# Attention of the second batch and the feed-forward of two chunks written as joint units, with the high parts of the products rounded by VectorE

## The chip, the core and the metric

The program runs on one core of a Trainium2 chip. The metric is the device time of one execution in microseconds (us). The core has five engines with a queue each: PE (TensorE, the matrix engine), DVE (VectorE), ACT (ScalarE, which evaluates functions such as exp and SiLU), POOL (GpSimd) and SP (SyncE, which issues the transfers). Each engine works its own queue in order; semaphores order them against each other.

## The reference

Two layers, each an attention and a feed-forward, with a layer norm over the sum of input and output. The change is in the second layer, whose two parts are:

```python
# hidden_states: (B, 1024, 128), B = 2; 16 heads of 8
qk = hidden_states @ qk_w.T + qk_b
v = hidden_states @ v_w.T + v_b
scores = jnp.einsum('bhqd,bhkd->bhqk', qkh, qkh) / math.sqrt(DH)
scores = scores + _ialsh_mask(qkh, hash_a)
probs = jax.nn.softmax(scores, axis=-1)
ctx = jnp.einsum('bhqk,bhkd->bhqd', probs, vh)
...
def expert_step(acc, w):            # 8 experts, 128 -> 512 -> 128
    wg, wu, wd = w
    h = jax.nn.silu(x @ wg) * (x @ wu)
    return (acc + h @ wd, None)
...
x = _layernorm(x + _L1_attn_ref(x, ...), axis=-1)
x = _layernorm(x + _L1_ffn_ref(x, ...), axis=-1)
```

## The kernel before

The first layer takes some 330 us and is not touched. The second layer is `attend` and then `feed`, both written out engine by engine: each engine's function is a list of instructions in program order, and the waits on semaphores (`wait_ge`) are written by hand. What stands first in an engine's list runs first, and an engine whose next instruction waits does nothing else.

**Attention.** The 16 heads of both batches make 8 groups of 4 heads (`NG`, 4 to a batch, `HG`). A group has two halves of 512 queries and eight tiles of 128 keys, so 16 units, and a batch has 64 (`UPB`). In a unit PE multiplies the scores of 4 heads (L1855, four matmuls of 32 rows, side by side in the array, into two pairs of PSUM banks, a "slot"), ACT takes exp of each pair (L1743, two ACTIVATEs of 128x1024 from PSUM into `ex_scores`), and PE multiplies the exps with the values (L1881, four matmuls of 32 columns that the trace shows as eight) into one PSUM bank, two units behind the scores (`LAG`). PE may write the next scores into three slots (`SLOTS`); `ex_scores` has four buffers (`EXB`). At certain units PE also turns things (transposes through `ident`): the output of a half (L1839), the q and k sides of the next group (L1483). DVE copies them out of PSUM, divides, prepares the next group (`prepare`), and splits one expert's weights a group into a high and a low half-precision part (`split`, L1770 and L1772; SP fetches them, two experts ahead).

**Feed.** The 2048 rows make four chunks of 512, two to a batch. Chunk c needs the whole attention of its rows. A step is one expert's quarter of 128 hidden columns, so a chunk has 32 steps (`STEPS`) and the whole 128. In a step PE makes the gate product from three matmuls (high by high, high by low, low by high parts; L2217), then the up product from three more, then adds the down products of two steps ago to the chunk's sum (L2203, three matmuls). ACT takes SiLU of the gate (L2119) and rounds the previous product's high part to half precision (L2113); DVE multiplies SiLU and up (L2157) and subtracts the high part for the low part (L2150). Gate and up have two PSUM banks each, in turn. A chunk begins with a matmul on the scaled identity (L2186, `begin`) that puts the chunk's input into its sum, and its layer norm is worked out beside the next chunk (`beside`). The middle experts run in loops of the engines (`whole`).

Before the change the lists run: 64 units of batch 0, a branch that rarely computes anything (`rescued`), 64 units of batch 1, then 128 steps. The norm and turn of chunk 0 stand beside the last group of attention.

Of the kernel before, what the change touches and what calls it, by code (L numbers as in the profile page):

```python
# [1430 lines left out]
def sides(nc, g, ctx):  # L1431
# [67 lines left out]
    stage.clear, stage.prepare, stage.take_q, stage.take_k = clear, prepare, take_q, take_k  # L1499
# [175 lines left out]
def attend(nc, g, a, m, ctx, pj, pr, rescued, following):  # L1675
# [18 lines left out]
    EXB = 4  # L1694

# [6 lines left out]
    slot = lambda n: pb[:, 2 * (n % SLOTS):2 * (n % SLOTS) + 2, :]  # L1702
    pv_bank = lambda half: pb[:, 6 + half, :]

# [5 lines left out]
    o_ready = sem("at_o_ready")  # L1710
# [23 lines left out]

    def scalar(act):
        for u in range(B * UPB):
            G, half, kt = of_unit(u)
            for pair in range(PAIRS):
                n = u * PAIRS + pair
                act.wait_ge(s_ready, 2 * (n + 1))  # L1740
                if pair == 0 and u >= EXB:
                    act.wait_ge(pv_done, u - EXB + 1)
                nc.scalar.activation(ex[:, u % EXB, 2 * pair:2 * pair + 2, :], slot(n), ACT.Exp).then_inc(exp_done, 1)  # L1743
# [4 lines left out]
            if G == NG - 1 and half == 0 and kt == 5:  # L1748
                following.take_x(act, 0, pv_bank(1))
# [12 lines left out]

    def vector(dve):
        def take_pv(G, half):
            dve.wait_ge(pv_done, G * UPG + (half + 1) * GT)
            nc.vector.tensor_copy(oT[:, half * CH:(half + 1) * CH], pv_bank(half)).then_inc(oT_ready, 1)

# [13 lines left out]
        def first_half(G):  # L1781
            if G == 0:
                pj.stats(dve, 3)
                pj.norm(dve, 3)
                pj.take_qkv(dve, 2, 0, pv_bank(1))
                pj.take_qkv(dve, 2, 1, pv_bank(1))
            elif G != HG:
                take_pv(G - 1, 1)
                take_out(dve, G - 1, 1, pv_bank(1))
# [9 lines left out]
            if G < NG - 1:  # L1799
                pr.prepare(dve, G + 1)  # L1800
            else:
                following.norm_in_stats(dve, 0)
                following.norm_in(dve, 0)
            split(G)

        def second_half(G):
            take_pv(G, 0)
            take_out(dve, G, 0, pv_bank(0))
            if G < NG - 1:
                take_sides(G + 1)  # L1810
            else:
                following.norm_in_stats(dve, 1)
                following.low_x(dve, 0)
# [5 lines left out]
            if G == 2:  # L1819
                pj.bits_first(dve, 1)  # L1820
                pj.bits_last(dve, 1)

        for G in range(NG):
            first_half(G)
            second_half(G)
            if G == HG - 1:
                take_pv(G, 1)
                take_out(dve, G, 1, pv_bank(1))
                rescued.vector(dve)
        take_pv(NG - 1, 1)  # L1830

    def last_out(dve):
        take_out(dve, NG - 1, 1, pv_bank(1))

    def turn_out(pe, G, half):
        pe.wait_ge(oT_ready, HALVES * G + half + 1)
        for i in range(TPC):
            t = half * TPC + i
            last = nc.tensor.transpose(pv_bank(half)[:, i * P:(i + 1) * P], oT[:, t * P:(t + 1) * P], g.ident[:, :])  # L1839
        last.then_inc(o_turned, 1)  # L1840

    def tensor(pe):
        def scores(u):
            G, half, kt = of_unit(u)
            if kt == 0:
                pe.wait_ge(qT_ready, HALVES * G + half + 1)
            if half == 0 and kt % TPC == 0:
                pe.wait_ge(kT_ready, HALVES * G + kt // TPC + 1)
            if u >= 1:
                pe.wait_ge(exp_done, u * PAIRS - 1)  # L1850
            for pair in range(PAIRS):
                for i in range(2):
                    h = 2 * pair + i
                    part = slice(h * AUG, (h + 1) * AUG)
                    nc.tensor.matmul(slot(u * PAIRS + pair)[:, i, :], kT[part, G % 2, kt * P:(kt + 1) * P],  # L1855
                                     qT[part, G % 2, half * CH:(half + 1) * CH], start=True, stop=True).then_inc(s_ready, 1)

        def bank_free(G, half):
# [11 lines left out]
            if half == 1 and HG <= G < NG - 1:  # L1870
                pe.wait_ge(o_ready, HALVES * G)
            if half == 1 and G == NG - 1:
                pe.wait_ge(following.xh_ready, 1)

        def values(u):
# [4 lines left out]
            for h in range(HPG):  # L1880
                last = nc.tensor.matmul(pv_bank(half)[h * AUG:(h + 1) * AUG, :], va[:, G % 2, kt, h, :], ex[:, u % EXB, h, :],  # L1881
                                        start=(kt == 0), stop=(kt == GT - 1))
            last.then_inc(pv_done, 1)

        def aside(u):
            G, half, kt = of_unit(u)
            if half == 0 and kt == 3 and G not in (0, HG):
                turn_out(pe, G - 1, 1)
# [24 lines left out]
            if G == NG - 1 and half == 0 and kt == 5:  # L1913
                pe.wait_ge(o_ready, HALVES * G)
                following.turn_x(pe, 0, pv_bank(1))
            if half == 1 and kt == 3:
                turn_out(pe, G, 0)
            if half == 1 and G < NG - 1:
# [13 lines left out]
        for b in range(B):  # L1932
            for u in range(b * UPB, (b + 1) * UPB):
                scores(u)
                if u >= b * UPB + LAG:
                    values(u - LAG)
                aside(u)
            for u in range((b + 1) * UPB - LAG, (b + 1) * UPB):
                values(u)
            if b == 0:  # L1940
                turn_out(pe, HG - 1, 1)
                rescued.tensor(pe)

    def turn_last(pe):
        turn_out(pe, NG - 1, 1)
    stage.sync = sync
    stage.gpsimd = gpsimd
    stage.scalar = scalar
    stage.last_out = last_out
    stage.turn_last = turn_last  # L1950
    stage.vector = vector
    stage.tensor = tensor
    return stage


def feed(nc, g, a, m, ctx):
# [10 lines left out]
    LAG = 2  # L1967
    STEPS = E * HC
    silu, h32, hh, hl, sums = m.silu, m.h32, m.hh, m.hl, m.sums
# [8 lines left out]
    pb = g.pb  # L1978
    gate_ps = lambda k: pb[:, 2 * (k % 2), :]
    up_ps = lambda k: pb[:, 2 * (k % 2) + 1, :]  # L1980
    sum_ps = lambda c: pb[:, 4 + c % 2, :]
# [7 lines left out]
    xT_ready = sem("fd_xT_ready")  # L1989
# [4 lines left out]
    silu_ready = sem("fd_silu_ready")  # L1994
    h_ready = sem("fd_h_ready")
# [5 lines left out]
    sums_turned = sem("fd_sums_turned")  # L2001
    out_vare_ready = sem("fd_out_vare_ready")
# [5 lines left out]
    def whole(eng, step, beside):  # L2008

        for c in range(NC):  # L2010
# [24 lines left out]
    def norm_stats(link, mv, of):  # L2035
        for i in range(TPC):
            last = nc.vector.bn_stats(stats[:, i, :], of[:, i * C:(i + 1) * C])  # L2037
        link(last)
        for i in range(TPC):
            last = nc.vector.bn_aggr(mv[:, i, :], stats[:, i, :])  # L2040
        link(last)

    def norm_in_stats(dve, c):
        link = chain(dve, dve_step, steps)
        b, t0, rows = c // CPB, (c % CPB) * TPC, slice(c * TPC, (c + 1) * TPC)
        zc = z[:, c % 2, :]
        link(nc.vector.tensor_tensor(  # L2047
            zc.rearrange("p (t g n) -> p t g n", t=TPC, g=HG),
            g.x0[:, rows, :].rearrange("p t (g n) -> p t g n", g=HG),
            g.ctx[:, b * HG:(b + 1) * HG, t0:t0 + TPC, :, :].rearrange("p g t h d -> p t g (h d)"), ALU.add))  # L2050
        norm_stats(link, mv_in, zc)
        nc.vector.tensor_scalar(vare[:, 0, :], mv_in[:, :, 1], LN_EPS, None, ALU.add).then_inc(in_vare_ready, 1)
# [8 lines left out]
    def low_x(dve, c):  # L2061
        dve.wait_ge(xh_ready, c + 1)
        nc.vector.tensor_tensor(g.xl[:, c * CH:(c + 1) * CH], xT[:, :], g.xh[:, c * CH:(c + 1) * CH],
                                ALU.subtract).then_inc(xl_ready, 1)
# [14 lines left out]
    def gpsimd(pool):  # L2079
# [15 lines left out]
        for c in range(NC):  # L2095
            if c >= 1:
                rsqrt_out(c - 1)
            if c < NC - 2:
                rsqrt_in(c + 2)
        rsqrt_out(NC - 1)  # L2100

    def scalar(act):
        def take_sums(c):
            act.wait_ge(summed, c + 1)
            if c >= 1:
                act.wait_ge(sums_turned, c)
            nc.scalar.activation(sums[:, :], sum_ps(c), ACT.Copy, scale=1.0 / W_SCALE).then_inc(sums_ready, 1)

        def high(n, k):

            act.wait_ge(h_ready, n + 1)
            wait(act, added, n - 2)
            nc.scalar.activation(hh[:, k, :], h32[:, k % 2, :], ACT.Copy).then_inc(hh_ready, 1)  # L2113

        def step(c, e, k):
            n = c * STEPS + e * HC + k
            act.wait_ge(gate_ready, n + 1)
            wait(act, h_ready, n - 1)
            nc.scalar.activation(silu[:, k % 2, :], gate_ps(k), ACT.Silu, scale=1.0 / W_SCALE).then_inc(silu_ready, 1)  # L2119
            if not (isinstance(n, int) and n == 0):  # L2120
                high(n - 1, (k - 1) % HC)
            if c >= 1 and isinstance(e, int) and e == 0 and k == LAG:
                take_sums(c - 1)

# [298 lines left out]
```

## Time and profile before

| what | value |
|---|---|
| median of 3 runs | 853.82 us (848.96 to 853.94) |
| the profiled execution | 851.56 us, of which 850.0 us from its first to its last instruction (the span) |
| PE, ACT, DVE busy, share of the span | 89%, 72%, 63% |
| mean granted clock of PE | 0.968 of full speed |
| first exp of batch 1's attention | 457.37 us |
| first matmul of the feed's first step | 582.48 us |
| end of the span | 850.0 us |

All times in the text count from the start of the span of that one execution. A busy share is an average over stages with different limits: the stage after 582 us is the feed alone, the one from 457 to 581 us the second batch's attention alone.

### The profile page before, as it was taken

What the parts mean: (1) busy time and instruction counts of PE and PEld (TensorE: products, weight loads), DVE (VectorE), ACT (ScalarE), POOL (GpSimd) and SP (SyncE); (2) the same over time, 40 slices, a digit from 0 to 9 for tenths busy, and PEclk for the clock granted to TensorE, in tenths of its full rate; (3) what the DMA queues carried; (4) which work ended last, traced back from release to release, by engine and by line L of the source; (5) the groups of instructions that cost most, each with busy time, mean ns of one, the idle gap of its engine ahead of it and who ended that gap; (6) DMA issues with size and microseconds to landing.
All of it is one profiled execution on the core that took longest, in us unless ns stands there. A gap on an engine that the chain in (4) does not pass through costs nothing.

```text
span 850.0 us, 15240 instructions
## 1 busy us (share of the span) xinstructions
PE 757.6 (89%) x5339; PEld 380.7 (45%) x5339; DVE 532.3 (63%) x1147; ACT 608.5 (72%) x957; POOL 64.6 (8%) x79
## 2 busy tenths in 40 slices
PE   5587868999999898989996989989999999999996
PEld 2365556777776663222222222223444444444442
DVE  4777876777978975443643134235767677776675
ACT  5644546788887866999996999997565555555553
POOL 2533220100101001000000000000000000000000
PEclk9879979999999999999997999999999999999999
DMA  7100000000000002100111010000000000000000
GB/s 238 51 1 1 0 8 1 2 2 2 2 2 2 2 2 76 38 17 22 38 39 39 1 39 1 1 1 1 1 0 2 0 13 1 0 13 1 0 13 13
DMA packets 18107, 14.49 MB, mean 17 GB/s; under 512 B 1093, under 2 KB 14840, under 8 KB 18040
## 3 DMA queue, kind: packets, MB, share of 16 engines
q1 hardware_dynamic: 18040, 13.60, 5.2%
q8 instruction: 42, 0.69, 0.3%
q14 instruction: 25, 0.20, 0.1%
HBM read 12.55 MB, written 1.05 MB: 16 GB/s over the span
## 4 chain that ended last, share of the span: by engine, by line
PE 33%; ACT 14%; issue 10%; DVE 3%; POOL 0%; DVEq 0%; POOLq 0%; ACTq 0%
ACT ex_scores L1743 14%; PE pb L2217 13%; PE pb L2203 7%; PE pb L1881 6%; PE pb L1855 3%; PE pb L1483 2%; DVE fd_hl L2150 1%; PE pb L1839 1%; PE pb L1374 1%; DVE fd_stats L2037 0%; ACT ex_scores L2119 0%; DVE moe L2142 0%; DVE moe L2047 0%; DVE w1l L1772 0%; PE pb L2069 0%
## 5 line engine op out<-in xcount | busy, mean ns | idle before, releaser
L1743 ACT ACTIVATE ex_scores<-pb 128x1024 f32<-128x1024 f32 x256 | 239.1, 1062 | 19.7 <-PE pb L1855 17.6
L2119 ACT ACTIVATE ex_scores<-pb 128x512 f32<-128x512 f32 x128 | 76.4, 597 | 107.2 <-PE pb L2217 107.2
L1881 PE MATMUL pb<-ex_scores,va 128*32 128x512 f32 x1024 | 138.5, 615 | 0.4 <-ACT ex_scores L1743 0.4
L2157 DVE SCALAR_TENSOR_TENSOR ex_scores<-pb,ex_scores 128x512 f32<-128x512 f32 x128 | 88.5, 692 | 74.3 <-PE pb L2217 61.3
L949 ACT ACTIVATE h<-pb,cols 128x512 f32<-128x512 f32 x128 | 89.6, 700 | 34.3 <-issue 17.4
L967 DVE TENSOR_TENSOR hl<-h,hh 128x512 f16<-128x512 f32 x128 | 87.4, 706 | 31.4 <-ACT hh L950 30.4
L2217 PE MATMUL pb<-xh,w1h 128*128 128x512 f16 x256 | 97.0, 379 | 0.0
L2217 PE MATMUL pb<-xl,w1h 128*128 128x512 f16 x256 | 97.0, 379 | 0.0
L2217 PE MATMUL pb<-xh,w1l 128*128 128x512 f16 x256 | 97.0, 379 | 0.0
L1855 PE MATMUL pb<-qT,kT 32*128 32x512 f32 x512 | 66.4, 507 | 29.0 <-ACT ex_scores L1743 21.6
L924 PE MATMUL pb<-w0h,hh 128*128 128x128 f16 x512 | 88.6, 221 | 2.2 <-DVE hl L967 2.2
L950 ACT ACTIVATE hh<-pb,cols 128x512 f16<-128x512 f32 x128 | 90.1, 704 | 0.0
L924 PE MATMUL pb<-w0h,hl 128*128 128x128 f16 x512 | 88.7, 221 | 0.0
L924 PE MATMUL pb<-w0l,hh 128*128 128x128 f16 x512 | 88.6, 221 | 0.0
L2150 DVE TENSOR_TENSOR fd_hl<-ex_scores,fd_hh 128x512 f16<-128x512 f32 x128 | 87.3, 682 | 0.1
L2113 ACT ACTIVATE fd_hh<-ex_scores 128x512 f16<-128x512 f32 x128 | 79.6, 622 | 0.9 <-DVE ex_scores L2157 0.9
L1855 PEld LDWEIGHTS pb<-qT,kT 32*128 32x128 f32 x512 | 25.4, 186 | 107.1 <-ACT ex_scores L1743 82.4
L924 PEld LDWEIGHTS pb<-w0h,hh 128*128 128x128 f16 x512 | 50.5, 99 | 5.5 <-DVE hl L967 2.7
L924 PEld LDWEIGHTS pb<-w0l,hh 128*128 128x128 f16 x512 | 50.5, 99 | 3.0
L2203 PE MATMUL pb<-fd_hh,w1h 128*128 128x512 f16 x128 | 48.7, 380 | 3.5 <-DVE fd_hl L2150 3.1
L924 PEld LDWEIGHTS pb<-w0h,hl 128*128 128x128 f16 x512 | 50.5, 99 | 0.0
L911 PE MATMUL pb<-xh,w0h 128*128 128x512 f16 x128 | 49.1, 383 | 0.3 <-issue 0.3
(266 smaller groups left out, 1078.2 us busy)
## 6 DMA issues: line engine op xcount, KB each, us to landing
raw<-in_L_ffn_w_dram SPq DMA_DIRECT2D x16, 256.0 KB, 5.9
at_raw<-in_L_ffn_Wg_dram SPq DMA_DIRECT2D x8, 256.0 KB, 2.6
at_raw<-in_L_ffn_Wu_dram SPq DMA_DIRECT2D x8, 256.0 KB, 3.0
at_raw<-in_L_ffn_Wd_dram SPq DMA_DIRECT2D x8, 256.0 KB, 3.5
x<-in_L_attn_x_dram SPq DMA_DIRECT2D x4, 256.0 KB, 2.9
out_dram<-moe SPq DMA_DIRECT2D x4, 256.0 KB, 2.3
w_v<-in_L_attn_W_value_dram SPq DMA_DIRECT2D x1, 256.0 KB, 4.4
w_k<-in_L_attn_W_key_dram SPq DMA_DIRECT2D x1, 256.0 KB, 3.9
```

Source lines behind the costliest of these rows:

```text
L924: last = nc.tensor.matmul(out_bank(q)[:, tok], lhs[:, q % 2, k, tok], rhs[:, e, w2], start=(k == 0 and j == 0), stop=(k == HC - 1 and j == 2))
L949: nc.scalar.activation(h32[:, k, :], hid_bank(k), ACT.Relu, scale=1.0 / W_SCALE, bias=b1)
L950: nc.scalar.activation(hh[:, q % 2, k, :], hid_bank(k), ACT.Relu, scale=1.0 / W_SCALE, bias=b1).then_inc(hh_ready, 1)
L967: nc.vector.tensor_tensor(hl[:, q % 2, k, :], h32[:, k, :], hh[:, q % 2, k, :], ALU.subtract).then_inc(hl_ready, 1)
L1743: nc.scalar.activation(ex[:, u % EXB, 2 * pair:2 * pair + 2, :], slot(n), ACT.Exp).then_inc(exp_done, 1)
L1855: nc.tensor.matmul(slot(u * PAIRS + pair)[:, i, :], kT[part, G % 2, kt * P:(kt + 1) * P], qT[part, G % 2, half * CH:(half + 1) * CH], star ...
L1881: last = nc.tensor.matmul(pv_bank(half)[h * AUG:(h + 1) * AUG, :], va[:, G % 2, kt, h, :], ex[:, u % EXB, h, :], start=(kt == 0), stop=(kt ...
L2113: nc.scalar.activation(hh[:, k, :], h32[:, k % 2, :], ACT.Copy).then_inc(hh_ready, 1)
L2150: nc.vector.tensor_tensor(hl[:, k, :], h32[:, k % 2, :], hh[:, k, :], ALU.subtract).then_inc(hl_ready, 1)
L2157: nc.vector.scalar_tensor_tensor(out=h32[:, k % 2, :], in0=up_ps(k), scalar=1.0 / W_SCALE, in1=silu[:, k % 2, :], op0=ALU.mult, op1=ALU.mu ...
L2203: last = nc.tensor.matmul(sum_ps(c), w[:, bass.ds(e, 1), wd], h[:, k, :], start=False, stop=False, skip_group_check=True)
L2217: last = nc.tensor.matmul(ps, lhs[:, bass.ds(e, 1), w], rhs[:, x], start=(i == 0), stop=(i == 2))
```

## The change

Batch 1's 64 units of attention become joint units `w` = 0 to 63. From unit 3 on (`BEGIN`) each carries one step of the feed of batch 0's chunks, n = w - 3, so that 61 of the 128 steps (`JOINT_STEPS`) stand inside the attention and 67 after it. In a joint unit ACT takes exp of the unit's first pair, then SiLU of the step before, then exp of the second pair. PE writes the next unit's first pair of scores, the values of the unit before, whatever is turned there, the second pair of scores, the down products of three steps ago (`LAG` is now 3), gate and up. To make room in PSUM, scores have two slots in place of three, the values one bank, gate and up one bank each, and the gate's bank also takes what is turned. `ex_scores` has three buffers, the fourth holds SiLU and product. In the joint units DVE, no longer ACT, rounds the high part (`round_high`), and also turns out the first chunk's input (`copy_x`, `high_x`). The next group's preparation is cut in five parts over five units (`prepare_part`). All eight experts' weights are split during batch 0's attention, two a group. The first chunk's norm stands ahead of the joint units. The diff, cut to its core:

```diff
+    JOINT_SLOTS = 2
+    JOINT_EXB = 3
+    BEGIN = 3
+    JOINT_STEPS = UPB - BEGIN
...
     def scalar(act):
-        for u in range(B * UPB):
+        for u in range(UPB):
             for pair in range(PAIRS):
...
+                exponential(act, u, pair)
...
+    def joint_scalar(act):
+        for w in range(UPB):
+            n = w - BEGIN - 1
+            exponential(act, UPB + w, 0)
+            if n >= 0:
+                following.silu_of(act, n, n % HC, gate_ps)
+            if n == following.STEPS + following.LAG - 1:
+                following.take_sums(act, 0)
+            exponential(act, UPB + w, 1)
+        following.silu_of(act, JOINT_STEPS - 1, (JOINT_STEPS - 1) % HC, gate_ps)
...
-            split(G)
+            pr.prepare(dve, G + 1)
+            split(2 * G)
...
+            split(2 * G + 1)
...
+    def joint_vector(dve):
+        following.norm_in_stats(dve, 0)
+        following.norm_in(dve, 0)
+        following.copy_x(dve, 0, side_ps)
+        following.high_x(dve, 0)
+        following.low_x(dve, 0)
+        for w in range(UPB):
+            n = w - BEGIN - 1
+            G, at = HG + w // UPG, w % UPG
+            if n >= 0:
+                following.product(dve, n, n % HC, up_ps)
...
+            if n >= 1:
+                following.round_high(dve, n - 1, (n - 1) % HC)
+                following.low(dve, n - 1, (n - 1) % HC)
...
+    def joint_tensor(pe):
+        def next_scores(u, pair):
+            if u == UPB:
+                pe.wait_ge(exp_done, UPB * PAIRS)
+            else:
+                pe.wait_ge(exp_done, u * PAIRS + pair - 1)
+            scores(pe, u, pair)
...
+        for w in range(UPB):
+            n = w - BEGIN
...
+            if w < UPB - 1:
+                next_scores(UPB + w + 1, 0)
+            if w >= 1:
+                joint_values(UPB + w - 1)
...
+            if w < UPB - 1:
+                next_scores(UPB + w + 1, 1)
+            if n >= following.LAG:
+                following.joint_add(pe, n - following.LAG)
...
+            if n >= 1:
+                pe.wait_ge(following.silu_ready, n)
+            following.gate(pe, n, gate_ps)
+            if n >= 1:
+                pe.wait_ge(following.h_ready, n)
+            following.up(pe, n, up_ps)
...
+    def silu_of(act, n, k, ps):
+        act.wait_ge(gate_ready, n + 1)
+        wait(act, h_ready, n - 1)
+        nc.scalar.activation(silu[:, k % 2, :], ps, ACT.Silu, scale=1.0 / W_SCALE).then_inc(silu_ready, 1)
...
+    def round_high(dve, n, k):
+
+        dve.wait_ge(h_ready, n + 1)
+        wait(dve, added, n - LAG)
+        nc.vector.tensor_copy(hh[:, k, :], h32[:, k % 2, :]).then_inc(hh_ready, 1)
```

On ACT, at the change from attention to feed, stood before (`ex_scores<-pb 128x1024` is an exp of a pair, `ex_scores<-pb 128x512` a SiLU, `fd_hh` the high part):

```order
L2033 ACTIVATE xh<-pb 128x512
L1743 ACTIVATE ex_scores<-pb 128x1024 x20
L2119 ACT_TABLE_LOAD
L2119 ACTIVATE ex_scores<-pb 128x512 x2
L2113 ACTIVATE fd_hh<-ex_scores 128x512
L2119 ACTIVATE ex_scores<-pb 128x512
```

and now, in the joint units, with what each row waits for (L1776 is exp, L2361 SiLU):

```order
L1776 ACTIVATE ex_scores<-pb 128x1024 [waits at_pv_done,at_s_ready]
L2361 ACT_TABLE_LOAD [waits fd_h_ready]
L2361 ACTIVATE ex_scores<-pb 128x512 [waits fd_gate_ready]
L1776 ACT_TABLE_LOAD
L1776 ACTIVATE ex_scores<-pb 128x1024 [waits at_s_ready]
L1776 ACTIVATE ex_scores<-pb 128x1024 [waits at_pv_done,at_s_ready]
```

One SiLU now stands between the two exps of each unit from unit 4 on, and the built program has an `ACT_TABLE_LOAD` ahead of each SiLU and ahead of the exp behind it: 122 in the whole program, where before there were 2.

On PE, the second attention's rows stood by themselves, and the feed's behind them (its down products, L2203, follow gate and up from the third step on):

```order
L1855 MATMUL pb<-qT,kT 128x512 x4
L1881 MATMUL pb<-ex_scores,va 32x512 x12
L2186 MATMUL pb<-xh,fd_eye 128x512
L2217 MATMUL pb<-xh,w1h 128x512
L2217 MATMUL pb<-xl,w1h 128x512
L2217 MATMUL pb<-xh,w1l 128x512
```

and now a joint unit reads, from its first pair of scores to its up product (L2456 the down products, L2436 gate and then up):

```order
L1956 MATMUL pb<-qT,kT 128x512 x2
L1962 MATMUL pb<-ex_scores,va 32x512 x4
L1956 MATMUL pb<-qT,kT 128x512 x2
L2456 MATMUL pb<-fd_hh,w1h 128x512
L2456 MATMUL pb<-fd_hl,w1h 128x512
L2456 MATMUL pb<-fd_hh,w1l 128x512
L2436 MATMUL pb<-xh,w1h 128x512
L2436 MATMUL pb<-xl,w1h 128x512
L2436 MATMUL pb<-xh,w1l 128x512
```

The scores are cut in two pairs around the values, and the second pair, whose wait is for the unit's second exp, now stands ahead of the nine feed matmuls.

## Rows read from the trace of the kernel before

**Rows 1.** The page, part 1: busy time, share and instructions of each engine.

```profile
PE 757.6 (89%) x5339; PEld 380.7 (45%) x5339; DVE 532.3 (63%) x1147; ACT 608.5 (72%) x957; POOL 64.6 (8%) x79
```

**Rows 2.** Busy time by stretch: us, then each engine, clock, DMA share, GB/s.

```profile
460.00:470.00 10.00, 9.13 (x60) 2.03 (x60) 2.19 (x2) 9.34 (x11) 0.00 (x0) 0.76 0.25 79
462.00:581.00 119.00, 105.92 (x828) 30.59 (x820) 35.75 (x89) 115.40 (x126) 2.40 (x2) 0.97 0.04 14
590.00:840.00 250.00, 246.62 (x1147) 111.13 (x1146) 176.83 (x326) 143.47 (x258) 5.03 (x5) 1.00 0.01 4
```

**Rows 3.** ACT's groups by form: count, busy us, mean ns, idle before.

```profile
L1743 ACT ACTIVATE ex_scores<-pb 128x1024 f32<-128x1024 f32 x256 | 239.1, 1062 | 19.7 <-PE pb L1855 17.6
...
L2113 ACT ACTIVATE fd_hh<-ex_scores 128x512 f16<-128x512 f32 x128 | 79.6, 622 | 0.9 <-DVE ex_scores L2157 0.9
...
L2119 ACT ACTIVATE ex_scores<-pb 128x512 f32<-128x512 f32 x128 | 76.4, 597 | 107.2 <-PE pb L2217 107.2
...
L271 ACT ACT_TABLE_LOAD x1 | 1.3, 1283 | 0.8 <-PEq L2410 0.8
...
L2119 ACT ACT_TABLE_LOAD x1 | 1.3, 1283 | 0.0
```

**Rows 4.** Timeline at the first SiLU: start us, us, engine, line, operation.

```profile
575.59 5.61 ACT L1743 ACTIVATE ex_scores<-pb 128x1024 f32<-128x1024 f32 x6
...
581.22 1.28 ACT L2119 ACT_TABLE_LOAD   x1
...
582.91 0.38 PE L2217 MATMUL pb<-xh,w1l 128*128 128x512 f16 x1
...
583.33 0.60 ACT L2119 ACTIVATE ex_scores<-pb 128x512 f32<-128x512 f32 x1 [0.82 <-PE pb L2217]
```

**Rows 5.** Timeline of PE at the end of the second attention.

```profile
578.51 0.51 PE L1855 MATMUL pb<-qT,kT 32*128 32x512 f32 x4 [0.33 <-ACT ex_scores L1743]
...
578.95 1.92 PE L1881 MATMUL pb<-ex_scores,va 128*32 128x512 f32 x16
...
581.26 1.06 PE L1881 MATMUL pb<-ex_scores,va 128*32 128x512 f32 x8 [0.39 <-ACT ex_scores L1743]
...
582.25 0.10 PEld L2186 LDWEIGHTS pb<-xh,fd_eye 128*128 128x128 f16 x1 [0.84 <-issue]
```

**Rows 6.** Timeline of PE where chunk 2 begins.

```profile
713.03 0.38 PE L2217 MATMUL pb<-xh,w1h 128*128 128x512 f16 x1
...
715.19 0.38 PE L2186 MATMUL pb<-xh,fd_eye 128*128 128x512 f16 x1
```

**Rows 7.** Timeline between the two batches.

```profile
451.71 0.69 DVE L1766 COPY x<-pb 128x512 f32<-128x512 f32 x1 [1.19 <-PE pb L1881]
...
457.37 5.81 ACT L1743 ACTIVATE ex_scores<-pb 128x1024 f32<-128x1024 f32 x6 [7.17 <-PE pb L1855]
...
458.45 0.80 PE L1855 MATMUL pb<-qT,kT 32*128 32x512 f32 x4 [1.11 <-ACT ex_scores L1743]
```

**Rows 8.** Timeline of chunk 0's norm and its turn.

```profile
556.01 0.68 DVE L2047 TENSOR_TENSOR moe<-x,ctx 128x512 f32<-128x512 f32 x1
...
560.63 1.09 PE L2069 MATMUL pb<-ident,x 128*128 128x128 f32 x4 [2.08 <-DVE x L2057]
```

**Rows 9.** DVE's groups by form from 457 us on.

```profile
L2157 DVE SCALAR_TENSOR_TENSOR ex_scores<-pb,ex_scores 128x512 f32<-128x512 f32 x128 | 88.5, 692 | 74.3 <-PE pb L2217 61.3 <-ACT ex_scores L2119 11.3 <-issue 0.5
...
L2150 DVE TENSOR_TENSOR fd_hl<-ex_scores,fd_hh 128x512 f16<-128x512 f32 x128 | 87.3, 682 | 0.1
...
L1772 DVE SCALAR_TENSOR_TENSOR w1l<-at_raw,w1h 128x1536 f16<-128x1536 f32 x4 | 7.0, 1758 | 0.1
...
L1770 DVE TENSOR_SCALAR w1h<-at_raw 128x1536 f16<-128x1536 f32 x4 | 3.8, 953 | 0.0
```

**Rows 10.** Timeline at the change from group 2 to group 3.

```profile
424.20 0.69 DVE L1766 COPY x<-pb 128x512 f32<-128x512 f32 x1
...
426.37 0.66 PE L1839 MATMUL pb<-ident,x 128*128 128x128 f32 x4
```

More of the change, by code:

```diff
@@ L1869, in bank_free, with early_values @@
                 pe.wait_ge(pj.n1_ready, 2)
[L1870 to L1875, printed above, removed]
+        def early_values(u):
             G, half, kt = of_unit(u)
@@ L1879, in values @@
                 bank_free(G, half)
[L1880 to L1883, printed above, removed]
+            values(pe, u, pv_bank(half))
         def aside(u):
             G, half, kt = of_unit(u)
-            if half == 0 and kt == 3 and G not in (0, HG):
-                turn_out(pe, G - 1, 1)
+            if half == 0 and kt == 3 and G != 0:
+                turn_out(pe, G - 1, 1, pv_bank(1))
             if G == 0 and half == 0:
@@ L1930, in aside @@
                     pr.turn_k(pe, G + 1, 1, pv_bank(0))
[L1932 to L1942, printed above, removed]
+        for u in range(UPB):
+            both_scores(u)
+            if u >= LAG:
+                early_values(u - LAG)
+            aside(u)
@@ L2008, in whole @@
     def whole(eng, step, beside):
-        for c in range(NC):
+        for c in range(FIRST_WHOLE, NC):
             for k in range(HC):
@@ L2094, in gpsimd @@
         rsqrt_in(1)
[L2095 to L2113, printed above, removed]
+        rsqrt_out(0)
@@ L2118, in step @@
[L2118 to L2123, printed above, removed]
-        whole(act, step, lambda c, part: take_x(act, c + 1, turn_ps) if part == 2 and c < NC - 1 else None)
-        high(NC * STEPS - 1, HC - 1)
@@ new lines, in step @@
+            if not (isinstance(n, int) and n == before.JOINT_STEPS):
+                high(act, n - 1, (k - 1) % HC)
+            if isinstance(e, int) and e == 0 and k == LAG:
+                take_sums(act, c - 1)
+        for n in range(before.JOINT_STEPS, FIRST_WHOLE * STEPS):
+            step(n // STEPS, n % STEPS // HC, n % HC)
+        whole(act, step, lambda c, part: take_x(act, c + 1, turn_ps) if part == 2 and c < NC - 1 else None)
+        high(act, NC * STEPS - 1, HC - 1)
+        take_sums(act, NC - 1)
@@ L2168, in beside @@
                 norm_in(dve, c + 1)
-            if part == 2 and c >= 1:
-                norm_out(c - 1)
-            if part == 2 and c < NC - 1:
+            if part == 2:
+                norm_out(dve, c - 1)
+            if part == 3 and c < NC - 1:
                 low_x(dve, c + 1)
-            if part == 3 and c < NC - 2:
-                norm_in_stats(dve, c + 2)
+        for n in range(before.JOINT_STEPS, FIRST_WHOLE * STEPS):
+            step(n // STEPS, n % STEPS // HC, n % HC)
+            if n == before.JOINT_STEPS:
+                before.last_out(dve)
@@ new lines, in vector, with half_products @@
+        low(dve, NC * STEPS - 1, HC - 1)
+        stats_out(dve, NC - 1)
+        spread_out(dve, NC - 1)
+        norm_out(dve, NC - 1)
+    def half_products(pe, c, e, k, ps, lo, done):
+        x = slice(c * CH, (c + 1) * CH)
+        w = slice(lo + k * P, lo + (k + 1) * P)
+        for i, (lhs, rhs) in enumerate(((g.w1h, g.xh), (g.w1h, g.xl), (g.w1l, g.xh))):
+            last = nc.tensor.matmul(ps, lhs[:, bass.ds(e, 1), w], rhs[:, x], start=(i == 0), stop=(i == 2))
+        last.then_inc(done, 1)
@@ new lines, in begin, with end, add @@
+    def begin(pe, c, before):
+        if c == 1:
+            pe.wait_ge(sums_ready, 1)
+        if c == FIRST_WHOLE:
+            pe.wait_ge(before.o_ready, NG * (T // CH))
+        nc.tensor.matmul(sum_ps(c), eye[:, :], g.xh[:, c * CH:(c + 1) * CH], start=True, stop=False, skip_group_check=True)
+    def end(pe, c):
+        nc.tensor.matmul(sum_ps(c), eye[:, :], g.xl[:, c * CH:(c + 1) * CH], start=False, stop=True,
+                         skip_group_check=True).then_inc(summed, 1)
+    def add(pe, c, e, k, n):
+        pe.wait_ge(hl_ready, n + 1)
+        wd = slice(2 * H + k * P, 2 * H + (k + 1) * P)
+        for w, h in ((g.w1h, hh), (g.w1h, hl), (g.w1l, hh)):
+            last = nc.tensor.matmul(sum_ps(c), w[:, bass.ds(e, 1), wd], h[:, k, :], start=False, stop=False,
+                                    skip_group_check=True)
+        last.then_inc(added, 1)
@@ L2213, in step @@
-            wait(pe, h_ready, n - 1)
-            for ps, lo, done in ((gate_ps(k), 0, gate_ready), (up_ps(k), H, up_ready)):
-                w = slice(lo + k * P, lo + (k + 1) * P)
-                for i, (lhs, rhs) in enumerate(((g.w1h, g.xh), (g.w1h, g.xl), (g.w1l, g.xh))):
-                    last = nc.tensor.matmul(ps, lhs[:, bass.ds(e, 1), w], rhs[:, x], start=(i == 0), stop=(i == 2))
-                last.then_inc(done, 1)
+            pe.wait_ge(silu_ready, n - 1)
+            pe.wait_ge(h_ready, n - 1)
@@ L2230, in tensor @@
-        pe.wait_ge(eye_ready, 2)
-        pe.wait_ge(xl_ready, 1)
-        begin(0)
+                add(pe, c - 1, E - 1, k - LAG + HC, n - LAG)
+                if k == LAG - 1:
+                    end(pe, c - 1)
+                    begin(pe, c, before)
+            else:
+                add(pe, c, e - 1, k - LAG + HC, n - LAG)
         def beside(c, part):
-            if part == 0 and c == 0:
-                before.turn_last(pe)
-            if part == 0 and c >= 1:
-                turn_sums(c - 1)
+            if part == 1:
+                turn_sums(pe, c - 1, sum_ps(c - 1))
@@ L2239, in beside @@
             if part == 2 and c < NC - 1:
                 turn_x(pe, c + 1, turn_ps)
+        for n in range(before.JOINT_STEPS, FIRST_WHOLE * STEPS):
+            step(n // STEPS, n % STEPS // HC, n % HC)
+            if n == before.JOINT_STEPS:
+                before.turn_last(pe)
         whole(pe, step, beside)
         for k in range(HC - LAG, HC):
-            add(NC - 1, E - 1, k, NC * STEPS - HC + k)
-        end(NC - 1)
-        turn_sums(NC - 1)
+            add(pe, NC - 1, E - 1, k, NC * STEPS - HC + k)
@@ L2247, in feed @@
+        end(pe, NC - 1)
+        turn_sums(pe, NC - 1, sum_ps(NC - 1))
     stage.sync = sync
```

472 lines of the change are left out of this document (327 added, 145 removed).

## Prediction

> **What bounds the kernel now.** I read the shares of the page first [rows 1]: PE 89%, ACT 72%, DVE 63%. These are averages over stages, so the next view is busy time by stretch [rows 2]. In the second attention (462 to 581 us) ACT is busy 115.4 of 119 us and PE, by its modelled ends, 105.9. In the feed (590 to 840 us) PE is busy 246.6 of 250 us and ACT 143.5. So ACT sets the pace of one stage and PE that of the other, and mixing them could in principle fill both; the question is what a mixed unit costs on each engine.
>
> *A unit of attention.* From the first exp of batch 1 at 457.37 us [rows 7] to the end of the last at 581.20 us [rows 4] there are 128 exps, 0.967 us each, so a unit of two takes 1.935 us. Undisturbed, six exps take 5.61 us [rows 4]; with 1.06 us for a single one [rows 3] the next starts 0.91 us behind.
>
> *A step of the feed.* From 713.03 to 715.19 us PE starts ten matmuls [rows 6], 0.216 us apart; nine make 1.94 us. ACT waited 107.2 us in all ahead of its SiLUs for gate matmuls [rows 3], so it has slack there, and the high part that it rounds (0.62 us a step) was hidden.
>
> *PE's part in a unit of attention.* Four scores take 0.44 us until the values start (578.51 to 578.95), the values 0.99 us until the next matmul's weights are loaded (581.26 to 582.25) [rows 5].
>
> **The change, part by part.**
>
> *What PE and DVE do in a joint unit.* PE writes two pairs of scores apart, the values, and nine feed matmuls. If each pair takes the 0.44 us of a set of four, this is 0.44 + 0.99 + 0.44 + 1.94 = 3.81 us. (If half a set takes half the time it is 3.37; I take the dearer one, since all four rows of a set run side by side.) Before, a unit and a step cost 1.935 + 1.94 = 3.88 us. So even with nothing else in the way PE leaves a gain of 0.07 to 0.5 us a unit. DVE has product and low part, 0.69 + 0.68 us, and the added rounding, which I bound by the nearest rows: 0.32 us (a third of the 0.95 us of 1536 columns, also from f32 to half precision) and 0.69 us (the product) [rows 9]; I take 0.32, the same kind of cast. 1.7 to 2.1 us of DVE hide behind PE's 3.8.
>
> *What ACT does in a joint unit, and the term that decides.* The diff shows exp, SiLU, exp. The order of the built program shows more: a table load ahead of every SiLU and ahead of the exp behind it, 122 loads where there were 2. The trace has both of the old ones, and each took 1283 ns [rows 3]. The one at the change to the feed started 0.02 us behind the end of the last exp [rows 4], so it does not overlap the exp. ACT's chain from one second exp to the next is then: second exp to the next unit's first exp, 0.91; that exp, 1.06; 0.02 and the load, 1.28; SiLU, 0.60 [rows 3]; 0.01 and the load, 1.28; and between each load and what follows, a gap of 0.03 that I take from the 0.04 us between the end of the last gate matmul (582.91 + 0.38) and the SiLU that waited for it [rows 4]. Sum: 0.91 + 1.06 + 0.02 + 1.28 + 0.03 + 0.60 + 0.01 + 1.28 + 0.03 = 5.22 us. This lies above PE's 3.81 and DVE's 2, so ACT sets the period, at 1.34 us more than unit and step cost apart.
>
> *Does ACT wait for PE on top of that?* The wait for the gate sits on the SiLU and not on the load ahead of it, so the load runs while PE works. PE may write the second pair of scores only when the unit's second exp has ended; from there 0.04 us to start, 0.44 for the scores, five spacings of 0.216 up to the last gate matmul, its 0.38 us, 0.04 to ACT: 1.98 us. ACT gets to the SiLU 2.2 us after the same end (5.22 - 1.06 for the second exp's own time, less the SiLU, the second load and the gaps behind). PE is 0.2 us early: little, so an extra 0.2 to 0.4 us on PE for changes between kinds of matmul would begin to show. What is turned on PE waits for the SiLU before, 1.3 us ahead of the second exp, and is done before that exp ends; DVE's copies of it likewise. The load's own wait (a product of two steps ago) is long met.
>
> *The clock.* PE idles some 1.4 us in one piece per unit (5.22 less 3.81). In the attention it paused in every unit too, though only 0.33 to 0.39 us at a time ahead of scores and values [rows 5], and the granted clock was 0.97 over the stage; it was 0.76 in 460 to 470 us, after the gap between the batches [rows 2]. I take the upper level, 2.4 GHz, and price the lower one below.
>
> *Units 0 to 3 and the first chunk's norm.* Chunk 0's norm was hidden beside the last group. From its first instruction to the end of its turn took 5.7 us (556.01 to 561.72) [rows 8]; copy, high and low part add 0.69 + 0.32 + 0.69. It now starts together with unit 0, and the first gate stands behind three units and more (7 exps of 0.967 are 6.8 us), so some 0 to 2 us show; I take 0.5.
>
> *Splits moved into batch 0.* Four more splits, 0.95 + 1.76 us each [rows 9], stand on DVE between the last side of a group and the copy of the half's output, which PE waits for three units later. Where DVE is latest, that copy ended at 424.89 us and PE turned at 426.37 [rows 10], so 2.7 us more leave a stall of 1.2 us, in part covered by exps already supplied. The last split stands ahead of the copy at 451.71 us [rows 7], in front of the change of batches, and shifts it by some 1.5 us. Together 0 to 3 us; I take 1.5.
>
> *The rest of the feed.* 67 steps are left. In the profile before, the first matmul after chunk 2's beginning starts at 715.41 us [rows 6], which leaves 134.6 us to the end of the span at 850.0, for the steps from the 67th on and the last norm. Five steps stand ahead of them from where the joint units stop (5 x 1.94 = 9.7). 144.3 us, and 1 us for starting again.
>
> *The sum, against the profiled execution.* First exp of batch 1 at 457.4 + 1.5 + 0.5 = 459.4 us. Start of unit 3's second exp, 7 x 0.967 later: 466.2. Sixty joint units with a SiLU, 60 x 5.22 = 313.2: 779.4. From there the last exp (1.06), nine feed matmuls and the last values (0.04 + 1.94 + 0.99) give 783.4. With 145.3 for the rest the span is 928.7 us. Outside the span lie 1.56 us (851.56 - 850.0): 930.3 us, against 851.56, 9.2% more. The median of the runs shown is 853.82, 2.3 us above this execution; I leave the forecast at **930 us**.
>
> The Trainium skill ("ScalarE: Activation LUTs", section "Table sets: the hidden batching unit") gives the rule that speaks against this change: batch activations by set, not by function. By the two rows of 1283 ns the trace agrees on the size of a load.
>
> **The rivals.**
>
> *A drain with every switch.* Behind the load at 581.22 + 1.28 the SiLU began only at 583.33 us, 0.82 us later [rows 4]. I put this down to the gate matmul that ended at 583.29. If it was the engine settling, and the gate a coincidence, each of 120 loads would cost 0.79 us more than I took: 95 us, 1025 us. Against it speaks how closely the SiLU follows the gate. The same page of the Trainium skill (section "What ACT_TABLE_LOAD costs") has about 1380 ns of drain beside each load, 2.66 us a switch; this would add 166 us and give some 1096. The whole switch here took 2.12 us from exp to SiLU, wait included, so the row does not bear the page's figure out in full.
>
> *The load is cheap when it repeats (the other side).* Both rows are the first load of their set. If a set once loaded is switched to in far less, ACT's 2.66 us without loads drop below PE, PE sets the period at 3.37 to 3.81 us, and the time falls by 60 x (5.22 - 3.81) = 85 us to 846, or 820 at 3.37: no slower than before. It decides from a period of 3.91 us, that is from loads of 0.63 us. For it: no second load of a set is in the trace. Against: two different sets took the same 1283 ns, which looks like a copy of fixed size.
>
> *PE at its lower level.* If the idle piece in each unit dropped PE to 1.2 GHz, matmul spacings double and scores take 0.80 us instead of 0.51, as at 458.45 us [rows 7]. The gate would be ready some 1.6 us later, 1.4 beyond the SiLU: 84 us more, 1014 us. Against: with its pauses in every unit the attention kept 0.97 [rows 2].
>
> **How the numbers follow.** The forecast has 0.85, the drain 0.06, the lower clock 0.04, the cheap load 0.05. Low end of the forecast: loads that overlap the ends of the exps and SiLUs as two ACTIVATEs do (0.15 each) and no gaps, 60 x 0.36 = 22 us less: 908. High end: PE 0.4 us late for each SiLU (24 us) and 0.1 us more gap at each load (12 us): 966. The range 908 to 966 leaves out the three rivals, 0.15. About 1% is what a measurement of this kernel can tell from no change. Only the cheap load could end faster (0.02) or within 1% (0.03); 0.95 for slower.
>
> **What would show it.** The profile after should have 122 rows of table loads with 1283 ns, ACT busy nearly throughout from 466 to 780 us, and PE and DVE with idle time there: about 3.8 and 2 of each 5.2 us. Ahead of a load on ACT there should be no idle time, ahead of a SiLU almost none. The first exp of batch 1 should start within 3 us of 457, and the last 67 steps should look as before. I am wrong if SiLUs wait for gates by several tenths (PE then sets the period), if loads after the first are short, or if rows show idle time behind every load.

## The result, and the profile after

The changed kernel takes 932.47 us (median of 4 runs, 930.42 to 935.06) against 853.88 before: a ratio of 1.093, 95% interval 1.0891 to 1.0968. Forecast were 930. The profiled execution took 932.77 us with a span of 931.3.

Busy time over the whole span (the page's first part, to be held against [rows 1]):

```profile
PE 795.6 (85%) x5339; PEld 387.7 (42%) x5339; DVE 561.3 (60%) x1215; ACT 733.3 (79%) x1010; POOL 64.3 (7%) x79
```

ACT gained 124.8 us of busy time, and the list of its groups by form says with what (count, busy us, mean ns, idle before):

```profile
L1776 ACT ACTIVATE ex_scores<-pb 128x1024 f32<-128x1024 f32 x256 | 244.2, 1037 | 25.0 <-PE pb L1956 23.1
...
L2361 ACT ACT_TABLE_LOAD x61 | 78.3, 1283 | 1.1
L1776 ACT ACT_TABLE_LOAD x60 | 77.0, 1283 | 1.1
```

With the one load at the start of the program these are the 122 loads of the order, each 1283 ns like the two in [rows 3]: 121 in the second layer, 155 us. By stretch, to be held against [rows 2] (busy us of PE, its weight loads, DVE, ACT, POOL, then the granted clock): the joint units, then the feed alone.

```profile
480.00:770.00 290.00, 237.82 (x1252) 83.35 (x1248) 129.16 (x275) 284.95 (x280) 3.02 (x3) 0.98 0.01 2
800.00:920.00 120.00, 119.89 (x563) 55.00 (x561) 86.42 (x163) 70.06 (x126) 3.05 (x3) 1.00 0.02 5
```

ACT is busy 285.0 of 290 us in the joint units, PE only 237.8 and DVE 129.2. The feed alone looks as before. One joint unit in the timeline (start, duration, engine, line):

```profile
600.87 1.94 ACT L1776 ACTIVATE ex_scores<-pb 128x1024 f32<-128x1024 f32 x2
...
601.94 0.50 PE L1956 MATMUL pb<-qT,kT 32*128 32x512 f32 x2 [0.59 <-ACT ex_scores L1776]
...
602.38 0.39 PE L2456 MATMUL pb<-fd_hh,w1h 128*128 128x512 f16 x1
...
602.82 1.28 ACT L2361 ACT_TABLE_LOAD   x1
...
603.46 0.38 PE L2436 MATMUL pb<-xh,w1l 128*128 128x512 f16 x1
...
604.12 0.60 ACT L2361 ACTIVATE ex_scores<-pb 128x512 f32<-128x512 f32 x1
...
604.73 1.28 ACT L1776 ACT_TABLE_LOAD   x1
...
606.03 1.94 ACT L1776 ACTIVATE ex_scores<-pb 128x1024 f32<-128x1024 f32 x2
...
609.28 0.60 ACT L2361 ACTIVATE ex_scores<-pb 128x512 f32<-128x512 f32 x1
```

The reader is to follow ACT: two exps from 600.87, a load at 602.82, SiLU at 604.12, a load at 604.73, two exps at 606.03. None of ACT's rows marks idle time. The last gate matmul started at 603.46 and ended, by its 0.38 us, at 603.84, while the load ran until 604.10. From SiLU to SiLU it is 5.16 us (604.12 to 609.28).

The places where the sum stood:

```profile
455.39 0.68 DVE L1812 COPY x<-pb 128x512 f32<-128x512 f32 x1
...
461.52 4.90 ACT L1776 ACTIVATE ex_scores<-pb 128x1024 f32<-128x1024 f32 x5 [9.03 <-PE pb L1956]
...
467.99 1.94 ACT L1776 ACTIVATE ex_scores<-pb 128x1024 f32<-128x1024 f32 x2 [1.56 <-PE pb L1956]
...
470.87 1.94 ACT L1776 ACTIVATE ex_scores<-pb 128x1024 f32<-128x1024 f32 x2 [0.94 <-PE pb L1956]
...
472.83 1.28 ACT L2361 ACT_TABLE_LOAD   x1
```

```profile
782.83 1.02 ACT L1776 ACTIVATE ex_scores<-pb 128x1024 f32<-128x1024 f32 x1
...
786.06 0.39 PE L2436 MATMUL pb<-xh,w1h 128*128 128x512 f16 x1
```

| term | forecast | measured |
|---|---|---|
| first exp of batch 1 | 459.4 | 461.52 |
| from there to the second exp of unit 3 | 6.8 | 9.35 (to 470.87) |
| 60 joint units | 313.2 (5.22 each) | 311.96 (to 782.83; 5.20 each) |
| to the first matmul of the rest of the feed | 4.0 | 3.23 (to 786.06) |
| the rest of the feed and the last norm | 145.3 | 145.2 |
| span | 928.7 | 931.3 |

### The profile page after: what moved, and what is told of

Read it like the earlier page. It is cut to its first block, busy times and chain, and to the rows that moved or that the text cites. A ratio compares the mean times of both kernels' runs of the same rounds, so it can differ in the third digit from the quotient of the medians.

```text
span 931.3 us, 14812 instructions
## 1 busy us (share of the span) xinstructions
PE 795.6 (85%) x5339; PEld 387.7 (42%) x5339; DVE 561.3 (60%) x1215; ACT 733.3 (79%) x1010; POOL 64.3 (7%) x79
## 4 chain that ended last, share of the span: by engine, by line
ACT 31%; PE 17%; issue 14%; DVE 3%; POOLq 0%; POOL 0%; DVEq 0%; ACTq 0%
ACT ex_scores L1776 18%; ACT L2361 7%; PE pb L2436 7%; ACT ex_scores L2361 4%; PE pb L2456 3%; PE pb L1962 3%; ACT L1776 2%; PE pb L1956 2%; PE pb L1505 1%; DVE w1l L1819 1%; PE pb L1374 1%; PE pb L1944 1%; DVE w1h L1817 0%; DVE x L1812 0%; DVE kT L1501 0%
## 5 line engine op out<-in xcount | busy, mean ns | idle before, releaser
L1776 ACT ACTIVATE ex_scores<-pb 128x1024 f32<-128x1024 f32 x256 | 244.2, 1037 | 25.0 <-PE pb L1956 23.1
L1956 PE MATMUL pb<-qT,kT 32*128 32x512 f32 x512 | 97.2, 509 | 73.8 <-ACT ex_scores L1776 67.0
L2361 ACT ACTIVATE ex_scores<-pb 128x512 f32<-128x512 f32 x128 | 76.4, 597 | 59.1 <-PE pb L2436 58.4
L1956 PEld LDWEIGHTS pb<-qT,kT 32*128 32x128 f32 x512 | 36.2, 186 | 179.3 <-ACT ex_scores L1776 142.1
L2436 PE MATMUL pb<-xh,w1h 128*128 128x512 f16 x256 | 98.3, 384 | 0.2
L2436 PE MATMUL pb<-xl,w1h 128*128 128x512 f16 x256 | 98.3, 384 | 0.0
L2436 PE MATMUL pb<-xh,w1l 128*128 128x512 f16 x256 | 98.1, 383 | 0.0
L924 PE MATMUL pb<-w0h,hh 128*128 128x128 f16 x512 | 90.5, 223 | 2.3 <-DVE hl L967 2.2
L924 PE MATMUL pb<-w0l,hh 128*128 128x128 f16 x512 | 90.5, 223 | 0.0
L2361 ACT ACT_TABLE_LOAD x61 | 78.3, 1283 | 1.1
L1776 ACT ACT_TABLE_LOAD x60 | 77.0, 1283 | 1.1
```

The costliest lines, as they stand in the source:

```text
L924: last = nc.tensor.matmul(out_bank(q)[:, tok], lhs[:, q % 2, k, tok], rhs[:, e, w2], start=(k == 0 and j == 0), stop=(k == HC - 1 and j == 2))
L1776: nc.scalar.activation(ex_of(u)[:, 2 * pair:2 * pair + 2, :], slot(n), ACT.Exp).then_inc(exp_done, 1)
L2361: nc.scalar.activation(silu[:, k % 2, :], ps, ACT.Silu, scale=1.0 / W_SCALE).then_inc(silu_ready, 1)
L2436: last = nc.tensor.matmul(ps, lhs[:, bass.ds(e, 1), w], rhs[:, x], start=(i == 0), stop=(i == 2))
```

## Experiments

The theory: the table loads that the alternation of exp and SiLU brings make ACT the bound of a joint unit. The rivals: the mixing itself costs (order on PE, single banks, the clock); ACT waits for PE and the loads are partly hidden. All kernels are the changed one with one edit, or an earlier run of this list with one more; the diffs show the core of each edit, and where none is shown the words say all of it. Times are medians, and the kernel before ran on the same chips at 850 to 853 us (medians per chip); the ratios are taken on one chip.

**Without the loads.**

```diff
-                following.silu_of(act, n, n % HC, gate_ps)
+                following.silu_of(act, n, n % HC, gate_ps, ACT.Tanh)
```

> In the joint units ACT takes tanh of the gate in place of SiLU (so the products of the first 61 steps are others); everything else is the changed kernel. The built program has 2 table loads, not 122. If the loads set the pace (my theory), the period of a joint unit falls from 5.16 us to what PE needs, 3.81, and the time from 932 by 60 x 1.35 = 81 us to about 851 (840 to 862). Rival: the mixing itself is what costs, by single PSUM banks, changes between kinds of matmul or a lower clock; then the time stays within 10 us of 932.

Measured: 868.18 us, ratio to before 1.0181 (1.0129 to 1.0234). So 64 us of the loss of 79 go with the loads, and the mixing as such is not what costs 9%; what it costs without loads are the 18 us (1.8%) that are left against the kernel before. But the forecast of 851 was missed by 17 us, and the time lies outside the range that I gave. The timeline shows a period of 3.90 us in a plain unit:

```profile
599.60 1.94 ACT L1776 ACTIVATE ex_scores<-pb 128x1024 f32<-128x1024 f32 x2
599.64 0.50 PE L1956 MATMUL pb<-qT,kT 32*128 32x512 f32 x2
...
600.07 1.06 PE L1962 MATMUL pb<-ex_scores,va 128*32 128x512 f32 x8
...
601.07 0.50 PE L1956 MATMUL pb<-qT,kT 32*128 32x512 f32 x2
...
601.50 0.39 PE L2456 MATMUL pb<-fd_hh,w1h 128*128 128x512 f16 x1
...
603.00 0.60 ACT L2361 ACTIVATE ex_scores<-pb 128x512 f32<-128x512 f32 x1 [1.47 <-PE pb L2436]
...
603.50 1.94 ACT L1776 ACTIVATE ex_scores<-pb 128x1024 f32<-128x1024 f32 x2
...
603.54 0.50 PE L1956 MATMUL pb<-qT,kT 32*128 32x512 f32 x2
```

and the stage as a whole (columns as in [rows 2]):

```profile
480.00:700.00 220.00, 219.98 (x1207) 79.05 (x1199) 122.86 (x259) 130.00 (x162) 2.01 (x2) 1.00 0.01 2
```

ACT now waits (1.47 us ahead of its tanh, in the brackets of other such units too) and PE does not (busy 219.98 of 220 us): first pair of scores 0.43 us (599.64 to 600.07), values 1.00, second pair 0.43, and the rest 2.04 for nine matmuls and the change back. I had 3.81 for these. And the mean over the 60 units is 4.08 us (the second exp of unit 3 stands at 473.11, that of unit 63 at 717.97). The rest is what PE turns in 21 of them, which I had taken as hidden:

```profile
620.10 1.06 PE L1962 MATMUL pb<-ex_scores,va 128*32 128x512 f32 x8
621.09 0.66 PE L2463 MATMUL pb<-ident,fd_sums 128*128 128x128 f32 x4
621.68 0.50 PE L1956 MATMUL pb<-qT,kT 32*128 32x512 f32 x2
```

A turned set between values and scores takes 0.59 us of PE (621.09 to 621.68), and the unit 4.49 us in place of 3.90: 12.4 us for the 21 sets. The first units, which have no down products yet, are shorter (3.26 us), so that the mean gives 0.18 us a unit, 10.9 us; the 0.09 in each plain unit make 5.4 more. That these 16.3 us come so near to the 17 is in part chance. My 81 us were counted from 5.16 us a unit, where the mean of the changed kernel was 5.20, 2.4 us the other way; and this execution stood 2.2 us later where the sixty units begin (473.11 against 470.87), a delay that it had already at the first exp of batch 0 (328.10 against 324.88), ahead of anything the edit touches. In the kernel before, 19 of the 21 sets lay in the stage that ACT bounds; the one shown here and the turn of chunk 1 lay in the feed.

**More loads.**

```diff
             exponential(act, UPB + w, 1)
+            if n >= 0:
+                nc.scalar.activation(spare[:, w:w + 1], g.minus_half[:, 0:1], ACT.Silu)
```

> One SiLU of a single column is put behind the second exp of each joint unit from unit 4 on, so that 118 more table loads stand on ACT (240 in all). Theory: each load costs its 1.28 us on the path, 118 x 1.283 = 151 us, and 60 small ACTIVATEs of some 0.2 us 12 us more: 932 + 163 to 170 = about 1098 us. Rival, that ACT has idle time in the joint units and loads are partly hidden: less than 80 us more.

Measured: 1102.34 us, 169.9 above the changed kernel. ACT's rows:

```profile
599.95 1.02 ACT L1777 ACTIVATE ex_scores<-pb 128x1024 f32<-128x1024 f32 x1
600.99 1.28 ACT L2364 ACT_TABLE_LOAD   x1
602.29 0.60 ACT L2364 ACTIVATE ex_scores<-pb 128x512 f32<-128x512 f32 x1
602.90 1.28 ACT L1777 ACT_TABLE_LOAD   x1
604.20 1.02 ACT L1777 ACTIVATE ex_scores<-pb 128x1024 f32<-128x1024 f32 x1
605.24 1.28 ACT L1798 ACT_TABLE_LOAD   x1
606.53 0.20 ACT L1798 ACTIVATE at_spare<-minus_half 128x1 f32<-128x1 f32 x1
606.74 1.28 ACT L1777 ACT_TABLE_LOAD   x1
608.04 1.02 ACT L1777 ACTIVATE ex_scores<-pb 128x1024 f32<-128x1024 f32 x1
```

From exp to exp of one kind it is now 8.09 us (599.95 to 608.04), 2.93 more than 5.16: two loads (2.57), the small ACTIVATE (0.20), 0.02 of gap at each change, and some 0.1 because the two exps no longer overlap. Each added load comes on the path in full, with its 1283 ns, and nothing beyond some 0.02 us lies between a load and what follows it.

**The high part on ACT again.** `following.high` behind the SiLU in `joint_scalar`, and `round_high` gone from `joint_vector`.

> The rounding of the high part goes back from DVE to ACT in the joint units, behind the SiLU. Theory: ACT is the bound, so its 0.62 us less some overlap of 0.1 with the SiLU lengthen each unit: 60 x 0.52 = 31 us, about 963 (958 to 970). Rival: ACT waits for PE somewhere in the unit and the rounding hides there: under 5 us.

Measured: 967.02 us, 34.6 above the changed kernel where 31 were forecast. So this part of the change, taken alone, is worth some 35 us where ACT is the bound.

**Less work on PE.** The third pair of operands is left out of gate and up in the joint units.

> In the joint units PE leaves out the third matmul (low weights by high input) of each gate and up product: two of nine feed matmuls, 0.43 us a unit, less work on PE. Theory: nothing moves, 932 within 4 us, because ACT sets the pace. Rival, PE or the wait for the gate sets it: 60 x 0.43 = 26 us less, 906, or half of that if only the gate's wait counts.

Measured: 933.0 us, against 932.47: nothing. PE's work and the wait for the gate are not on the path of the changed kernel, but for single units (see the lower level of PE below).

**SiLU without loads.** SiLU(x) is x/2 (1 + tanh(x/2)), and tanh needs no other table than exp in the built program.

```diff
+    def tanh_of(act, n, k, ps):
...
+        nc.scalar.activation(silu[:, k % 2, :], ps, ACT.Tanh, scale=0.5 / W_SCALE).then_inc(tanh_ready, 1)
...
+        nc.vector.scalar_tensor_tensor(out=silu[:, k % 2, :], in0=silu[:, k % 2, :], scalar=1.0, in1=gate,
+                                       op0=ALU.add, op1=ALU.mult).then_inc(silu_ready, 1)
```

> The reference's function without the loads: in the joint units ACT takes tanh of half the gate and DVE makes SiLU of it, (tanh + 1) times gate, with one more instruction of 0.69 us on the gate's bank before the product with up. My theory after the run without loads: PE now sets the period (3.90 us in a plain unit, 4.08 in the mean with what is turned), and DVE's 2.5 us and the bank held 0.7 us longer hide; so the time is that run's 868 within 8 us. Rival: the longer hold of the gate's single bank delays the next gate, and the time is 10 to 40 us more.

Measured: 867.18 us, as without DVE's instruction (868.18). DVE's added 0.69 us and the longer hold of the bank hide behind PE. (In this run and those built on it with tanh, ACT also waits for the last product of the joint units before it goes on to the rest of the feed.) With the loads gone the joint units still lose to the kernel before: ratio 1.0178 (1.013 to 1.0226).

**Four scores at once.** In the run with tanh:

```diff
                 next_scores(UPB + w + 1, 0)
+                next_scores(UPB + w + 1, 1)
             if w >= 1:
...
-                pe.wait_ge(exp_done, u * PAIRS + pair - 1)
+                pe.wait_ge(exp_done, u * PAIRS)
```

and tanh behind both exps on ACT.

> As the run with tanh and DVE's extra instruction, and PE writes all four scores of a unit at once (both pairs behind the unit's second exp), with ACT's tanh moved behind both exps. If PE sets the period and a pair alone costs as much as four together (0.43 us), a unit falls from 4.08 to 3.65 us in the mean: 60 x 0.43 = 26 us less, 842 (835 to 850), below the kernel before at 850 by about 1%. Rival: ACT, which now waits for scores with nothing else to do, takes over the period and the gain is under 10 us.

Measured: 847.69 us, ratio to before 0.9929 (0.9904 to 0.9955): faster than the changed kernel by far, and than the kernel before by 0.7%. That is a little less than the 1% that the prediction took as what can be told, but all 11 runs (845.03 to 848.46) lie below all 16 of the kernel before on that chip (849.33 to 857.88). ACT's rows of a plain unit:

```profile
679.31 1.94 ACT L1776 ACTIVATE ex_scores<-pb 128x1024 f32<-128x1024 f32 x2 [0.51 <-PE pb L1956]
681.68 0.60 ACT L2366 ACTIVATE ex_scores<-pb 128x512 f32<-128x512 f32 x1 [0.43 <-PE pb L2452]
682.79 1.94 ACT L1776 ACTIVATE ex_scores<-pb 128x1024 f32<-128x1024 f32 x2 [0.52 <-PE pb L1956]
```

The period is 3.48 us (679.31 to 682.79), 0.42 less than 3.90, as forecast. Of the 26 us 19.5 arrived. The trace shows where some 4 us of the rest stayed: in the 21 units with a turned set, whose period went from 4.49 to 4.24 us in the mean, 0.2 to 0.3 less in all but one. The gate shares its bank with what is turned, and with no second pair of scores in between PE now comes to the gate before DVE has copied the turned set out:

```profile
505.20 0.66 PE L1505 MATMUL pb<-ident,qs 128*128 128x128 f32 x4
...
506.64 0.10 PEld L2452 LDWEIGHTS pb<-xh,w1h 128*128 128x128 f16 x1 [0.63 <-DVE qT L1497]
```

In the first units, where no feed step fills PE, a unit now takes 2.85 us, since ACT waits 0.91 us for scores. The last run below takes this for part of the loss.

**The same order with SiLU.**

> The same new order of scores and exps, but with SiLU and its 120 loads as in the changed kernel. Theory: ACT's chain of exps, SiLU and loads is as long as before, so the time stays at 932 within 6 us although PE has 0.43 us a unit less to do. Rival: part of the changed kernel's time was PE's order and not the loads, and the time falls by 15 to 26 us.

Measured: 932.59 us. PE's order and 0.43 us a unit change nothing as long as the loads stand on ACT.

**The high part on ACT, with PE as the bound.** In the kernel with four scores at once.

> The run with tanh and four scores at once, with the rounding of the high part back on ACT behind the tanh in the joint units. Where PE sets the period and ACT idles 0.5 us ahead of each unit's exps, both engines have room for it: theory 848 within 4 us, no change. Rival: ACT's 0.5 us push its exps behind PE's next scores, or free DVE, and the time moves by more than 6 us either way.

Measured: 846.56 us against 847.69, on another chip; the ratios to the kernel before are 0.9937 and 0.9929: the same. What gave 35 us where ACT was the bound gives nothing here.

**The first units.** Pairs written apart in the first three units alone.

> The run with tanh and four scores at once, with the pairs of scores written apart only in the first three joint units, where no feed step fills PE while ACT waits for scores. Those units took 2.85 us there and two or three of them 1.94 to 2.5 in the changed kernel: theory 2 to 3 us less, about 845. Rival: the norm of chunk 0 is then waited for in their place and nothing moves (848 within 1.5).

Measured: 846.56 us, a ratio of 0.9934 to the kernel before where the run with four scores had 0.9929: nothing moved. In its trace the second exp of unit 3 starts at 470.18 us, 9.06 behind the first exp of batch 1 (461.12). With four scores at once it starts 0.93 behind the unit's first at 470.02, so at 470.95, 9.48 behind its first exp (461.47): 0.4 us came through. With the pairs apart throughout, in the run with tanh, the same stretch took 9.59 us (461.05 to 470.64), so the four scores had lost nothing here that could be won back. ACT waited 1.57 and 0.66 us for scores in these units. So the rival has the time right; that the norm is what holds these scores up is not shown.

## Why the prediction was right

*The deciding term.* The chain on ACT was forecast as 5.22 us and measured as 5.16 in a plain unit. The loads cost what the two rows before showed. Sixty units came to 312.0 us in place of 313.2; the 0.06 us that a plain unit came out shorter, 3.6 us in sixty, were made up in part by three longer units (6.13, 6.01 and 5.65 us), which were not in the sum. Left out and added by experiment, the loads moved the time by 64 us down and 170 us up; PE's work and its order did not move it while the loads stood.

*ACT does not wait for PE.* Right: the gate was ready 0.26 us ahead of the end of the load (603.84 and 604.10), where 0.2 was worked out, and the run with less work on PE confirmed it. It was close, as two units show, of which the next paragraph has one.

*PE at its lower level.* I priced this rival at 84 us, for every unit. It came in short stretches only: the granted clock was 0.98 over the joint units, and two of the 60 SiLUs waited for their gate, 0.98 and 0.86 us, each in a stretch with a granted clock of 0.50 (1.2 GHz), where the gate's matmuls stand 0.43 us apart in place of 0.216:

```profile
556.15 0.63 PE L2436 MATMUL pb<-xh,w1h 128*128 128x512 f16 x1
...
556.57 0.63 PE L2436 MATMUL pb<-xl,w1h 128*128 128x512 f16 x1
...
557.00 0.63 PE L2436 MATMUL pb<-xh,w1l 128*128 128x512 f16 x1
...
557.67 0.60 ACT L2361 ACTIVATE ex_scores<-pb 128x512 f32<-128x512 f32 x1 [0.98 <-PE pb L2436]
```

Ahead of the second pair of scores PE paused 1.2 us in a plain unit and 0.6 where something is turned, in place of the 1.4 that I took.

*The drain with every switch.* Refuted: the SiLU stands 0.02 us behind the end of its load. The 0.82 us in [rows 4] were the wait for the gate. The 1380 ns of drain that the Trainium skill has beside each load ("ScalarE: Activation LUTs", section "What ACT_TABLE_LOAD costs") are not in these rows; the 1283 ns of the same section are.

*The load that is cheap when it repeats.* Refuted: 121 loads in the second layer, with 1283 ns in the mean. Here I also mis-sized the price that I gave: without loads I had 846 us, and the run without them took 868, on the slower side of the kernel before. The step that failed is PE's 3.81 us a unit, which left out the turned sets (0.59 us each, 21 of them) and 0.09 us a unit. What I called hidden is hidden only while ACT is the bound.

*Splits in batch 0.* Under-sized: 0 to 3 us, taken as 1.5. From the first exp of batch 0 to the first of batch 1 it took 132.86 us before (324.51 to 457.37) and 136.64 after (324.88 to 461.52): 3.8 us. 1.5 of them are the last split ahead of the copy, as priced: the values end at 453.93 us, and the copy starts at 455.39 (451.71 in [rows 7], as the values end). 1.9 were already lost during the batch, which I had taken as mostly covered, and 0.5 came behind the copy. The sign that the first exp of batch 1 would start within 3 us of 457 did not come; it started 4.2 us behind 457.37.

*Units 0 to 3.* Under-sized by 2.0 us: ACT waited 1.56 and 0.94 us for scores there, behind values and chunk 0's turn on a PE at the lower clock (0.52 of full speed in 464 to 470 us). I had 0.5 for all of it, put ahead of the first exp.

*DVE's rounding.* 0.42 us, not 0.32; off the path either way. *The rest of the feed:* 145.2 us against 145.3.

## What to carry to other kernels

Before two stages are mixed on one engine, list the functions that it will alternate between: the diff showed none of the 120 table loads that decided the time, the order of the built program all of them. Work that is free beside a bound engine has to be priced again once another engine becomes the bound: the turned sets and the scores in two pairs cost nothing while the loads made ACT the bound, and decided between slower and faster than before once the loads were gone. The gain that mixing can bring is the difference between the sum of the stages and the largest engine's work in the mixed unit; here, on PE, it was 0.4 us of 3.9 at best, and only with a function that stays in one table.

## What the runs showed of the hardware

A load that repeats costs as much as the first, in both directions, and ACT runs on 0.01 to 0.02 us behind it. Two matmuls of 32 rows side by side took the 0.43 us of four. And the granted clock of PE was lower in runs where PE paused longer: 1.00 in the stage (480 to 700 us) of the run without loads, where PE never stopped; 0.98 in the changed kernel with 0.9 us of pause in the mean of its units of 5.16; 0.95 and 0.94 in the runs with less work on PE and with the high part on ACT, with 1.2 to 1.3 us; and 0.81 with the added loads, with 2.6 us in a unit of 8.09, so that part of the matmuls ran at 1.2 GHz. But the same order with SiLU kept 0.98 with 1.3 us of pause a unit, so the length of the pauses alone does not tell the clock, and what does is not shown. In the run with the high part on ACT a plain unit grew by 0.52 us (5.16 to 5.68), as forecast, and ten SiLUs waited 8.3 us in all for their gates, each in a stretch with a granted clock of 0.50; in the changed kernel two waited 1.8 us. These 6.5 us more cover the 3.6 that this run took beyond its forecast.
